# A decoder layer on eight cores: first layer's projections without padding, loads on two queues, new orders

**Profiler page.** The page is one execution under the profiler, slowest core; times in us unless marked ns, Lnnn a source line. Parts: engine busy times, 40 slices in busy tenths (PEclk is TensorE's granted clock), DMA queues, the critical chain, the costliest instruction groups (busy, mean ns, idle before and its releaser), DMA issues.

```text
span 122.4 us, 3595 instructions; the slowest of 8 cores (119.8 to 122.4 us)
## 1 busy us (share of the span) xinstructions
PE 103.4 (84%) x1393; PEld 73.6 (60%) x1393; DVE 86.5 (71%) x242; ACT 69.3 (57%) x143; POOL 44.8 (37%) x105
## 2 busy tenths in 40 slices
PE   3931999979999999989999999987599969898851
PEld 1321687766887677568665876664464648776620
DVE  6560059899999979898285835589839795738861
ACT  4040069997489451549726836694654676884320
POOL 5460299910000000620035004583944263667350
PEclk9995589999999999999999999999855999999995
DMA  3689930000000000000000000000000000000112
GB/s 89 143 183 375 265 106 0 3 0 5 1 3 0 0 7 3 7 0 5 1 5 4 0 7 0 5 0 6 1 5 3 7 1 7 0 5 0 43 36 92
DMA packets 4111, 4.36 MB, mean 36 GB/s; under 512 B 512, under 2 KB 3456, under 8 KB 4096
## 3 DMA queue, kind: packets, MB, share of 16 engines
q1 hardware_dynamic: 4096, 4.14, 12.2%
HBM read 3.55 MB, written 0.52 MB: 33 GB/s over the span
## 4 chain that ended last, share of the span: by engine, by line
PE 58%; DVE 19%; issue 11%; ACT 4%; DMA 3%; POOL 1%; SPq 1%; DVEq 0%; ACTq 0%
PE pair L809 16%; PE pair L943 10%; PE pair L849 6%; DVE neg_max_b L697 4%; PE pair L918 4%; ACT expo_b L602 4%; PE pair L967 3%; PE pair L888 3%; PE pair L859 3%; DMA x_in_b<-in_x 3%; DVE work_b L684 2%; PE pair L907 2%; PE pair L952 2%; PE pair L868 2%; DVE max_b L680 2%
## 5 line engine op out<-in xcount | busy, mean ns | idle before, releaser
L697 DVE TENSOR_REDUCE neg_max_b<-pair 128x4 f32<-128x1024 f32 (+1 forms) x32 | 33.6, 1082 | 8.0 <-PE pair L809 7.9
L602 ACT ACTIVATE expo_b<-pair 128x1024 f32<-128x1024 f32 (+1 forms) x32 | 27.7, 912 | 14.4 <-PE pair L809 14.4
L849 PE MATMUL pair<-xnT_b,wqk_sb 128*128 128x256 f32 x64 | 16.9, 416 | 3.5 <-DMA wqk_sb<-in_wqk 3.5
L809 PE MATMUL pair<-feat_q_b,feat_k_b 32*128 32x128 f32 x448 | 17.5, 290 | 1.5 <-ACT expo_b L602 0.8
L809 PEld LDWEIGHTS pair<-feat_q_b,feat_k_b 32*128 32x128 f32 x448 | 14.5, 190 | 5.0 <-issue 4.5
L943 PE MATMUL pair<-expo_b,vals_b 128*32 128x128 f32 x448 | 16.2, 286 | 0.9 <-ACT expo_b L602 0.9
L849 PEld LDWEIGHTS pair<-xnT_b,wqk_sb 128*128 128x128 f32 x64 | 12.8, 208 | 5.6 <-issue 3.7
L680 DVE MAX8 max_b<-work_b 128x8 f32<-128x128 f32 x32 | 9.0, 290 | 7.9 <-issue 7.2
L943 PEld LDWEIGHTS pair<-expo_b,vals_b 128*32 128x32 f32 x448 | 11.8, 113 | 3.7 <-ACT expo_b L602 1.4
L514 POOL TENSOR_SCALAR_AFFINE_SELECT expo_b<-expo_b 128x512 f32<-128x512 f32 x16 | 9.9, 638 | 8.8 <-ACT expo_b L602 8.7
L454 POOL TENSOR_TENSOR var_eps_b<-mv_b,eps_t 128x1 f32<-128x1 f32 x12 | 2.5, 205 | 28.7 <-DVE mv_b L662 28.7
(11 more groups left out here) (108 smaller groups left out, 176.5 us busy)
## 6 DMA issues: line engine op xcount, KB each, us to landing
wqk_sb<-in_wqk SPq DMA_DIRECT2D x2, 512.0 KB, 8.5
x_in_b<-in_x SPq DMA_DIRECT2D x4, 128.0 KB, 3.5
ctx_both<-in_ctx SPq DMA_DIRECT2D x1, 512.0 KB, 7.4
out<-x_in_b SPq DMA_DIRECT2D x4, 128.0 KB, 1.7
wo_gh_sb<-in_wo_gh SPq DMA_DIRECT2D x1, 392.0 KB, 6.4
pads_sb<-in_pads SPq DMA_DIRECT2D x1, 256.0 KB, 8.9
wv_sb<-in_wv SPq DMA_DIRECT2D x1, 256.0 KB, 8.6
feat_q_b<-m_rows_b SPq DMA_DIRECT2D x16, 4.0 KB
```

The costliest lines, as they stand in the source:

```text
L602: act.activation(expo[b][:, slot_of(a, t, u), 2 * pr:2 * pr + 2, 0:width], pair_of(("scores", a, b, t, u), pr)[:, :, 0:width], ACT.Exp, sc ...
L697: dve.tensor_reduce(dst, src, AX.X, ALU.max, negate=True).then_inc(mx_done[b], 1)
L809: return pe.matmul(dst, lhsT, rhs, start=start, stop=stop, tile_position=(TILE * i, 0), skip_group_check=True)
L849: ins = pe.matmul(dst[:, n * SEQ:(n + 1) * SEQ], wqk_sb[:, f, "qk".index(t), g * P:(g + 1) * P], xnT[b][:, f, :], start=(f == 0), stop=(f ...
```

**Timings so far.**

| | before |
|---|---|
| median of 3 runs | 123.65 us (123.36 to 123.81) |
| profiled execution, its own time | 124.14 us |
| its span on the slowest core | 122.4 us |
| spans of the 8 cores | 119.8 to 122.4 us |
| TensorE busy | 103.4 us (84%), 1393 instructions |
| VectorE busy | 86.5 us (71%), 242 |
| ScalarE busy | 69.3 us (57%), 143 |
| GpSimd busy | 44.8 us (37%), 105 |
| read from HBM | 3.55 MB |

**Computes.**

```python
# block 1, per batch (256 x 256), after the layer norm
q, k, v = heads(x @ wq + bq), heads(x @ wk + bk), heads(x @ wv + bv)      # 16 heads, width 16
idx = relu((x @ wqi + bqi) @ (x[:128] @ wki + bki).T)
top_idx = top_k(idx, 64)                                                    # per query
w = softmax(concat(q @ k[top_idx], q @ k[128:]) / 4)
x = x + (w @ v_chosen) @ wo + bo
# block 2: x = x + dilated_attention(layernorm(x), ctx, ctx)
# block 3: h = ln(x) @ A[e]; x = x + sum over the 2 best experts of gate * h @ B[e]
```

**Patch.**

- `wqk` keeps its 256 columns. A row tile of 32 partitions gets two heads, of groups `g` and `g + 2`; one `project(t, b)` makes all four groups' worth in one bank. ScalarE copies it out four times as before, now with a scale of 1 on the 16 rows of the head that the copy is for and 0 on the others, and a bias that puts the constant 1.0 into the free half.
- The running maximum goes to row 0 of the tile for unit 1 and to row 16 for unit 0.
- The loads are dealt to two queues, SyncE's and ScalarE's.
- The constant fills (`fill_ones`, `fill`) go from VectorE to GpSimd.
- All orders are new. TensorE's begins with the index projections and scores; the Q and K projections follow them. The Q projections of both batches come ahead of the first maxima; `center_w` and `bias_w` too. VectorE mixes the top-k rounds of two query tiles.
- The PSUM banks of the steps are dealt anew to fit.

```diff
-        ("load_x", 0, 0), ("load_x", 0, 1), ("load_idx",), ("load_biases",), ("load_x", 1, 0), ("load_x", 1, 1),
-        ("load_w", "k"), ("load_w", "q"), ("load_ctx",), ("load_pads",), ("load_v",), ("load_tri",), ("load_late",),
+        ("load_x", 0, 0), ("load_idx",), ("load_x", 1, 0), ("load_w", "q"), ("load_w", "k"), ("load_ctx",),
+        ("load_pads",), ("load_tri",), ("load_wo",), ("m_load", 1, 0, 0, 0), ("m_load", 1, 0, 0, 1),
...
     "gpsimd": [
+        ("setup",), ("tables",), ("fill_ones",), ("root", 1, 0, 0), ("root", 1, 0, 1), ("root", 1, 1, 0),
+        ("root", 1, 1, 1), ("rotate_sin", "k", 0, 0), ("rotate_sin", "k", 0, 1), ("rotate_sin", "k", 1, 0),
+        ("fill", "k", 0), ("fill", "q", 1), ("rotate_sin", "k", 1, 1), ("fill", "k", 1), ("fill", "q", 0),
...
     "scalar": [
+        ("load_x", 0, 1), ("load_biases",), ("load_x", 1, 1), ("load_v",), ("load_rope",), ("load_bo",), ("load_wb",),
+        ("xn_out", 0, 0), ("idx_out", 0, 0), ("xn_out", 0, 1), ("xn_out", 1, 0), ("idx_relu", 0, 0),
...
     "vector": [
-        ("fill_ones",), ("ln_stats", 1, 0, 0), ("ln_stats", 1, 0, 1), ("ln_apply", 1, 0, 0), ("ln_stats", 1, 1, 0),
...
+        ("topk_max", 0, 0, 0), ("topk_replace", 0, 0, 0), ("topk_max", 0, 0, 1), ("topk_replace", 0, 0, 1),
+        ("topk_max", 0, 0, 2), ("topk_max", 0, 1, 0), ("topk_replace", 0, 0, 2), ("topk_replace", 0, 1, 0),
...
     "tensor": [
-        ("keep_warm", 9), ("xn_turn", 0, 0), ("xn_turn", 0, 1), ("idx_project", 0, 0), ("project", "k", 0, 0),
-        ("idx_scores", 0, 0), ("xn_turn", 1, 0), ("idx_project", 0, 1), ("project", "q", 0, 0), ("idx_scores", 0, 1),
...
-        ("project", "q", 1, 0), ("project", "q", 1, 1), ("scores", 1, 0, 0, 0), ("project", "k", 1, 0),
-        ("project", "k", 1, 1), ("maxima", 1, 1, 0, 0), ("project_v", 1), ("maxima", 1, 1, 0, 1),
+        ("keep_warm", 9), ("xn_turn", 0, 0), ("idx_project", 0, 0), ("xn_turn", 0, 1), ("xn_turn", 1, 0),
+        ("idx_scores", 0, 0), ("idx_project", 0, 1), ("xn_turn", 1, 1), ("idx_project", 1, 0), ("idx_scores", 0, 1),
+        ("idx_project", 1, 1), ("project", "q", 0), ("project", "q", 1), ("project", "k", 0), ("center_w",),
+        ("project_v", 0), ("bias_w",), ("mask_turn", 0, 0), ("maxima", 1, 0, 0, 0), ("project", "k", 1),
...
-        wqk_sb = sb("wqk_sb", [P, HALVES, 2, GROUPS * P])
+        wqk_sb = sb("wqk_sb", [P, HALVES, 2, DIM])
...
             def m_load(a, b, t, u):
+                at = 0 if a == 1 and u == 1 else MAX_ROW
...
             def project_out(t, b, u):
-                act.wait_ge(raw_ready[t + "1"][b], u + 1)
-                src = bank_of("project", t, b, u)
+                act.wait_ge(raw_ready[t + "1"][b], 1)
+                src = bank_of("project", t, b)
                 for n, g in enumerate(groups_of(u)):
                     ins = act.activation(feat[t + "1"][b][:, g, :], src[:, n * SEQ:(n + 1) * SEQ], ACT.Identity,
-                                         bias=b_of[t][:, g:g + 1])
+                                         bias=b_of[t][:, g:g + 1], scale=rows_of[u])
...
-            def project(t, b, u):
-                dst = take_bank(("project", t, b, u), feat_done[t + "1"][b], u + 1)
+            def project(t, b):
+                dst = take_bank(("project", t, b), feat_done[t + "1"][b], PARITIES)
...
-                for n, g in enumerate(groups_of(u)):
+                for n in range(HALVES):
                     for f in range(HALVES):
-                        ins = pe.matmul(dst[:, n * SEQ:(n + 1) * SEQ], wqk_sb[:, f, "qk".index(t), g * P:(g + 1) * P],
+                        ins = pe.matmul(dst[:, n * SEQ:(n + 1) * SEQ], wqk_sb[:, f, "qk".index(t), n * P:(n + 1) * P],
                                         xnT[b][:, f, :], start=(f == 0), stop=(f == 1))
...
-    def padded(w):
-        apart = np.zeros((*w.shape[:-1], HEADS, TILE), np.float32)
-        apart[..., 0:DH] = w.reshape(*w.shape[:-1], HEADS, DH)
-        return apart
+    def by_tile(w):
+        w = w.reshape(*w.shape[:-1], PARITIES, HALVES, TILES, DH)
+        return np.moveaxis(w, -4, -2).reshape(*w.shape[:-4], DIM)
```

More of the change, by code:

```diff
@@ L33 @@
 MAX_ROW = DH
-COUNT_ROWS = slice(DH + 1, DH + 5)
+PARITIES = 2
 PAD = TILE - DH
@@ L76 @@
[L76 to L80, removed]
@@ L109 @@
[L109 to L113, removed]
@@ L114 @@
[L114 to L118, removed]
@@ L119 @@
-        ("topk_max", 1, 0, 7), ("topk_replace", 1, 0, 7), ("mask", 1, 0), ("topk_replace", 0, 1, 6),
-        ("topk_max", 0, 1, 7), ("topk_replace", 0, 1, 7), ("mask", 0, 1), ("maxima", 1, 1, 0, 0, 0),
-        ("maxima", 1, 1, 0, 0, 1), ("maxima", 1, 1, 0, 1, 0), ("maxima", 1, 1, 0, 1, 1), ("center",),
-        ("topk_max", 1, 1, 0), ("topk_replace", 1, 1, 0), ("maxima", 1, 0, 1, 0, 0), ("maxima", 1, 0, 1, 0, 1),
-        ("topk_max", 1, 1, 1), ("bias_sum",), ("topk_replace", 1, 1, 1), ("topk_max", 1, 1, 2),
@@ L124 @@
-        ("maxima", 1, 0, 1, 1, 0), ("topk_replace", 1, 1, 2), ("maxima", 1, 0, 1, 1, 1), ("topk_max", 1, 1, 3),
-        ("topk_replace", 1, 1, 3), ("topk_max", 1, 1, 4), ("topk_replace", 1, 1, 4), ("topk_max", 1, 1, 5),
-        ("topk_replace", 1, 1, 5), ("topk_max", 1, 1, 6), ("topk_replace", 1, 1, 6), ("normalize", 1, 0, 0),
-        ("topk_max", 1, 1, 7), ("topk_replace", 1, 1, 7), ("mask", 1, 1), ("maxima", 1, 1, 1, 0, 0), ("x1", 0, 0),
-        ("ln_stats", 2, 0, 0), ("ln_apply", 2, 0, 0), ("maxima", 1, 1, 1, 0, 1), ("rotate_cos", 0, 0),
@@ new lines @@
+        ("topk_replace", 0, 0, 7), ("topk_replace", 0, 1, 4), ("mask", 0, 0), ("topk_max", 0, 1, 5),
+        ("topk_replace", 0, 1, 5), ("topk_max", 0, 1, 6), ("bias_sum",), ("topk_replace", 0, 1, 6),
+        ("topk_max", 0, 1, 7), ("maxima", 1, 0, 0, 0, 0), ("maxima", 1, 0, 0, 0, 1), ("topk_replace", 0, 1, 7),
+        ("maxima", 1, 0, 0, 1, 0), ("topk_max", 1, 0, 0), ("mask", 0, 1), ("topk_replace", 1, 0, 0),
+        ("maxima", 1, 0, 0, 1, 1), ("topk_max", 1, 0, 1), ("topk_replace", 1, 0, 1), ("topk_max", 1, 0, 2),
@@ new lines @@
+        ("topk_replace", 1, 0, 2), ("maxima", 1, 0, 1, 0, 0), ("maxima", 1, 0, 1, 0, 1), ("topk_max", 1, 0, 3),
+        ("topk_replace", 1, 0, 3), ("topk_max", 1, 0, 4), ("topk_replace", 1, 0, 4), ("topk_max", 1, 0, 5),
+        ("topk_replace", 1, 0, 5), ("topk_max", 1, 0, 6), ("topk_replace", 1, 0, 6), ("topk_max", 1, 0, 7),
+        ("topk_replace", 1, 0, 7), ("mask", 1, 0), ("maxima", 1, 0, 1, 1, 0), ("maxima", 1, 0, 1, 1, 1),
+        ("topk_max", 1, 1, 0), ("maxima", 1, 1, 0, 0, 0), ("maxima", 1, 1, 0, 0, 1), ("normalize", 1, 0, 0),
@@ new lines @@
+        ("topk_replace", 1, 1, 0), ("topk_max", 1, 1, 1), ("topk_replace", 1, 1, 1), ("maxima", 1, 1, 0, 1, 0),
+        ("maxima", 1, 1, 0, 1, 1), ("topk_max", 1, 1, 2), ("topk_replace", 1, 1, 2), ("topk_max", 1, 1, 3),
+        ("topk_replace", 1, 1, 3), ("topk_max", 1, 1, 4), ("topk_replace", 1, 1, 4), ("x1", 0, 0),
+        ("ln_stats", 2, 0, 0), ("ln_apply", 2, 0, 0), ("topk_max", 1, 1, 5), ("topk_replace", 1, 1, 5),
+        ("topk_max", 1, 1, 6), ("topk_replace", 1, 1, 6), ("topk_max", 1, 1, 7), ("topk_replace", 1, 1, 7),
@@ new lines @@
+        ("mask", 1, 1), ("rotate_cos", 0, 0), ("maxima", 1, 1, 1, 0, 0), ("maxima", 1, 1, 1, 0, 1),
+        ("maxima", 1, 1, 1, 1, 0), ("maxima", 1, 1, 1, 1, 1), ("normalize", 1, 1, 0), ("normalize", 1, 0, 1),
+        ("maxima", 2, 0, 0, 0, 0), ("maxima", 2, 0, 0, 0, 1), ("x1", 1, 0), ("ln_stats", 2, 1, 0),
+        ("ln_apply", 2, 1, 0), ("rotate_cos", 1, 0), ("x1", 0, 1), ("ln_stats", 2, 0, 1), ("maxima", 2, 0, 0, 1, 0),
+        ("maxima", 2, 0, 0, 1, 1), ("ln_apply", 2, 0, 1), ("rotate_cos", 0, 1), ("maxima", 2, 1, 0, 0, 0),
@@ new lines @@
+        ("normalize", 1, 1, 1), ("maxima", 2, 1, 0, 0, 1), ("maxima", 2, 1, 0, 1, 0), ("maxima", 2, 1, 0, 1, 1),
+        ("x1", 1, 1), ("ln_stats", 2, 1, 1), ("maxima", 2, 0, 1, 0, 0), ("maxima", 2, 0, 1, 0, 1),
+        ("ln_apply", 2, 1, 1), ("rotate_cos", 1, 1), ("maxima", 2, 0, 1, 1, 0), ("maxima", 2, 0, 1, 1, 1),
+        ("maxima", 2, 1, 1, 0, 0), ("maxima", 2, 1, 1, 0, 1), ("maxima", 2, 1, 1, 1, 0), ("normalize", 2, 0, 0),
+        ("x2", 0, 0), ("maxima", 2, 1, 1, 1, 1), ("ln_stats", 3, 0, 0), ("normalize", 2, 1, 0), ("x2", 1, 0),
@@ L149 @@
-        ("project", "q", 1, 0), ("project", "q", 1, 1), ("scores", 1, 0, 0, 0), ("project", "k", 1, 0),
-        ("project", "k", 1, 1), ("maxima", 1, 1, 0, 0), ("project_v", 1), ("maxima", 1, 1, 0, 1),
-        ("m_turn", 1, 0, 0, 1), ("idx_project", 1, 1), ("values", 1, 0, 0, 0), ("mask_turn", 1, 0),
-        ("idx_scores", 1, 1), ("m_turn", 1, 1, 0, 0), ("center_w",), ("m_turn", 1, 1, 0, 1), ("maxima", 1, 0, 1, 0),
-        ("scores", 1, 0, 0, 1), ("bias_w",), ("m_turn", 1, 0, 1, 0), ("maxima", 1, 0, 1, 1), ("values", 1, 0, 0, 1),
@@ L154 @@
-        ("mask_turn", 0, 1), ("scores", 1, 1, 0, 0), ("scores", 1, 0, 1, 0), ("o_turn", 1, 0, 0),
-        ("m_turn", 1, 0, 1, 1), ("values", 1, 1, 0, 0), ("o_features", 0, 0), ("scores", 1, 1, 0, 1),
```

(92 more changed lines are left out.)

159 lines of the change are left out of this document (59 added, 100 removed), and 6 rows, old and new, of the table BANKS_TAKEN.

**Forecast.** The prediction took TensorE, busy 103.4 of 122.4 us, and the late start as the limits. A gain of 4.5 to 5 us at the start and 5.5 us behind it made 10.3 us together, forecasting 113.3 us, between 110.0 and 118.0.

**After the run.** The kernel now needs 4.8% less time.

| | before | after |
|---|---|---|
| median | 123.5 us (123.19 to 123.81, 4 runs) | 117.57 us (117.45 to 117.88, 4 runs) |
| ratio | | 0.9524, 95% interval 0.9492 to 0.9556 |
| span of the slowest core, profiled | 122.4 us | 115.8 us |
| TensorE busy on it | 103.4 us | 96.1 us |
| TensorE not busy on it (span less busy) | 19.0 us | 19.7 us |

What follows compares the result with a forecast made beforehand.

Steps and rivals of the forecast that it cites:

- The work that goes: Q and K projections on TensorE: half of 64 instructions removed, taking 7.3 us of its work, a little more at low clock.
- The top-k near 10 us instead of 16.6, the mask near 19, the maxima near 20.5: Start of batch 0: index scores no longer wait behind K's weights, so the first maxima come 4.5 to 5 us earlier.
- Behind the mask: Batch 1's two projection pairs, 3.65 us each on the chain of waits, shrink to one single of 1.8, saving 5.5 us.
- ScalarE's own instructions keep their number: ScalarE over the whole kernel: the change leaves its instruction count as it was; no size in us given.
- Loads on a second queue and memsets: Start of the kernel: loads on ScalarE's queue and GpSimd's memsets ahead of the first roots cost up to 1 us.
- The way to the other side: Middle: new orders make VectorE or ScalarE the limit, TensorE falls to half clock in gaps, 125 us; slower given 0.05.

**Why the prediction was right in its direction and range, and missed the start.**

The prediction was 113.3 us, 110.0 to 118.0; the kernel takes 117.57. It forecast a gain of 10.3 us and 5.9 came. The time lies 0.4 us inside the upper end of the range: it holds because the range was wide, with a step of the sum missing that was to bring 4.5 to 5 us.

- **The work that goes, 7.3 us of TensorE or a little more.** Right: the projections' busy time fell from 16.9 to 8.6 us, and TensorE's from 103.4 to 96.1. With each projection issued twice in the new kernel the time was 124.2 us, all of the gain given back.
- **The top-k near 10 us instead of 16.6, the mask near 19, the maxima near 20.5: a gain of 4.5 to 5 us.** This step failed, and all of it is missing: the first maxima start at a median of 24.3 us against 24.0 before. Three terms were wrong. The top-k began at 10.1 to 11.9 us on the eight cores, as forecast, but the 16.6 of before was the latest core; over the cores it moved from a median of 14.4 to 10.8, 3.6 us and not 7. The mask came at a median of 22.35 instead of 19 (the sum's own terms give 18), because VectorE stands for a TensorE product in the centering of the expert weights, 3.02 us on the slowest core. And the maxima do not follow the mask by 1.5 us: on the slowest core the chain to them runs through TensorE's first Q projection and 7 us of ScalarE's copies and casts. With the centering put behind the mask, the mask came 2.4 us earlier and the time stayed at 117.7. The sum took the Q projection of batch 1 away from behind the first maxima and charged the start nothing for it; with that projection moved back behind them, and ScalarE's needed copies put first, the maxima came 1.7 us earlier and 2.2 us more lay behind (117.9). The new list also puts V, the centering and the bias products ahead of the first maxima: the start does more, not less.
- **Behind the mask, 5.5 us.** The size came: the stretch from the first maxima to the end fell from 96.2 to 90.2 us (medians over the cores), 6.0 us. The reason was half right. Work on this path does cost its time in the new orders: the one projection there, issued twice, added 2.4 us. But the sum let the old chain of waits shrink by the work taken from TensorE, and without the new orders it does not shrink; the two padded pairs were as long as what ScalarE and VectorE did beside them.
- **"ScalarE's own instructions keep their number."** Their number, yes (143 before and after); not their time. The masked copy takes 570 ns where the plain one took 468, 16 of them, 1.6 us, and eight of them stand in ScalarE's chain at the start.
- **Loads on a second queue and memsets, up to 1 us.** Not refuted: batch 1's x is read first at 7.91 us on the slowest core against 6.29 before, and with all loads on one queue again the new kernel took 116.9 us, with an interval that overlaps that of 117.6. The second queue is no part of the gain. The memsets were not measured by themselves.
- **The way to the other side, orders that leave TensorE at half clock.** It did not happen in the middle of this kernel (granted clock 1.00 from 20 to 55 us on core 0), but it was no idle thought: the same unpadded projections in the old orders took 127.4 us, against 123.8 for the kernel before.

The main cause of the measured gain is thus the halved projection work together with orders that fill what it leaves. Each alone is worth nothing: the orders with the old amount of work 124.2 us, the smaller work in the old orders 127.4, both together 117.6, where the kernel before takes 123.5 to 123.8. (The orders came with the fills on GpSimd and the second queue; the queue is no part of it, the fills were not separated.)

What ties them is that TensorE was in step with ScalarE and VectorE. In the old order the two padded pairs of batch 1 covered, in 9.0 us, the copies, casts and exponentials that ScalarE did beside them; with the pads gone the stretch was still 9.0 us, 6.65 of them ScalarE's. VectorE's mask of batch 1, which the same maxima need, was ready at 37.6 us on core 0 before and at 37.3 without the pads, for maxima that start at 37.9 in both. With the Q projection of batch 1 and its copies moved out of this stretch, the maxima waited for that mask on the two quickest cores and started at 37.7 and 37.8.

The clock took the rest. Without the pads in the old orders the first maxima came 1.9 us earlier on core 0, but TensorE had been busy for 1.40 of the 5 us from 15 to 20, its granted clock was 0.50 from 20 to 25, and the head start was gone by 28.9 us. On the slowest core the clock fell again (0.50 from 40 to 45 us, after 5 us of which TensorE was busy for 1.97), and TensorE spent 103.3 us busy on 1361 matmuls, as much as on 1393 before. The Trainium skill, "TensorE: Matmul & The Clock Gate", section "What's actually happening", says that "the default state is throttled, and activity releases the throttle"; these rows agree, 1.97 us busy and then 0.50, but core 0, busy for 2.11 us in the same stretch, kept 1.00.

In the new orders TensorE does 200 matmuls between 20 and 40 us on core 0 at clock 1.00, against 142 before at 1.00 and 116 with the old orders unpadded at 0.84. The first maxima of batch 1 even come later in them (42.2 us on core 0 against 37.95), but ahead of them TensorE has the second query tile of batch 0 to work on, from 32.6 us.

Which part of the new orders does it stays open. Index scores first, alone, left the old kernel at 123.8 us (the mask 0.2 us earlier: VectorE waited for the constants of its fills). Added to the unpadded projections in the old orders it gave 127.75, and with batch 1's Q early too 127.0. The Q projection put ahead of the index scores in the new kernel cost 6.8 us, but that run also put in a 2.33 us wait for a PSUM bank. So the order's parts don't add, and none was found that carries it alone.
